# The pass without experts: bias rows off TensorE, fewer VectorE steps and a new order; ScalarE normalises in the combining stage

### What does this kernel compute?

```python
h = h + _L0_ffn_ref(_layernorm(h), ...)          # 8 experts, top 2, weighted sum ("combining")
# layer 1, retention: src = layernorm(h)
v = src @ wv.T + bv;  g = src @ wg.T + bg        # q, k likewise, 8 heads of 16
qk = einsum(q, k) + dm
qk = qk / maximum(abs(qk.sum(-1)), 1)
o = qk @ v
mu = o.mean(-1)                                  # per head
o = (o - mu) / sqrt(((o - mu)**2).mean(-1) + 1e-6)
o = silu(g) * o
o = o @ wo.T + bo
x = _ln(src + o, n0_g, n0_b, 1e-5)
hh = gelu(x @ fc1_w.T + fc1_b)                   # 512 wide
hh = _ln(hh, ln_ffn_g, ln_ffn_b, 1e-6) @ fc2_w.T + fc2_b
h = h + _ln(x + hh, n1_g, n1_b, 1e-5)
# layer 1, experts: xf = layernorm(h)
affinity = sigmoid(xf @ gate_w.T)                # 16 experts
sel = top_k(affinity + expert_bias, 3)
gating = sel_aff / (sel_aff.sum(-1) + 1e-9)
h = h + swiglu(xf @ shared_gate_up.T) @ shared_down.T + sum_k gating_k * expert_k(xf)
```

### What was edited?

The row products that added a bias on TensorE are gone: GpSimd adds `bo` to the stored source in the combining stage, and the second-norm constant becomes the per-channel bias of a second shifted copy `x1Tc` that ScalarE writes. In the combining stage ScalarE normalises the source and copies the output; GpSimd forms the denominators. In the pass VectorE has fewer steps: no denominators, no separate mean, no copies of the chosen numbers, and the weights are normalised once, ahead of the final sum. The order of the pass is another one on all engines. The diff is cut to its core (signals, tiles and packing of weights left out).

```diff
-                root(ve_r, rs_r, rvar_ok, rrstd_ok, 0)
-                pool.wait_ge(w_late.sem, 16)
-                for b in range(B):
-                    if b + 1 < B:
-                        root(ve_r, rs_r, rvar_ok, rrstd_ok, b + 1)
+                def root_source(b):
+                    need(pool, rvar_ok, b, 1)
+                    need(pool, src_ok, b - 2, 1)
+                    nc.gpsimd.tensor_tensor(rs_r[:, b % 2], ve_r[:], neghalf[:, 0:NC], ALU.pow).then_inc(rrstd_ok.sem, 1)
+                def add_biases(b):
                     need(pool, src_ok, b, 1)
...
                     nc.gpsimd.tensor_tensor(h3, h3, n1b.unsqueeze(1).broadcast_to([P, NC, D]), ALU.add).then_inc(biased.sem, 1)
+                    need(pool, srcT_full, b, 1)
+                    nc.gpsimd.tensor_tensor(src_st[:, b % NR, :], src_st[:, b % NR, :], bo, ALU.add).then_inc(src_biased.sem, 1)
+                def denominators(b):
+                    need(pool, o_ok, b, 1)
+                    q = o_st[:, b % NR, :].rearrange("p (c n) -> p c n", c=NC)[:, :, D:]
+                    nc.gpsimd.tensor_tensor(q, q, dsum, ALU.add).then_inc(den_step.sem, 1)
+                    pool.wait_ge(den_step.sem, 2 * b + 1)
+                    nc.gpsimd.tensor_tensor(q, q, q, ALU.mult).then_inc(den_step.sem, 1)
+                    pool.wait_ge(den_step.sem, 2 * b + 2)
+                    nc.gpsimd.tensor_scalar(q, q, 1.0, 1e-6 * HD * HD, ALU.max, ALU.mult).then_inc(den_ok.sem, 1)
+                root_source(0)
+                pool.wait_ge(w_late.sem, 16)
+                for s in range(B + NR):
+                    if s + 1 < B:
+                        root_source(s + 1)
+                    if s < B:
+                        add_biases(s)
+                    if s >= NR:
+                        denominators(s - NR)
...
+                def source(b):
+                    need(act, nm_ok, b, 1)
+                    if b >= NR:
+                        need(act, srcT_full, b - NR, 1)
+                        act.wait_ge(src_put[b % NR].sem, src_put[b % NR].at(b // NR, 0))
+                    for c in range(NC):
+                        last = nc.scalar.activation(src_st[:, b % NR, c * D:(c + 1) * D], h1(b, c), ACT.Identity, bias=nm_r[:, b % 2, c:c + 1], scale=rs_r[:, b % 2, c:c + 1])
+                    last.then_inc(src_ok.sem, 1)
+                def put(b):
+                    need(act, o_full, b, 1)
+                    if b >= NR:
+                        act.wait_ge(o_put[b % NR].sem, o_put[b % NR].at(b // NR, 0))
+                    nc.scalar.activation(o_st[:, b % NR, :], banks[7][:, 0:NC * OW], ACT.Copy).then_inc(o_ok.sem, 1)
+                need(act, y_ok, NT0, 0)
+                saved(act, y_saved, NT0, 2)
                 for s in range(B + NR):
+                    if s < B:
+                        source(s)
+                    if s >= NR:
+                        put(s - NR)
                     if s < B:
...
                     need(dve, rrstd_ok, b, 1)
-                    if b >= NR:
-                        need(dve, srcT_full, b - NR, 1)
-                        dve.wait_ge(src_put[b % NR].sem, src_put[b % NR].at(b // NR, 0))
-                    normalise(src_st[:, b % NR, :], b, mv_r, rs_r).then_inc(src_ok.sem, 1)
+                    need(dve, src_ok, b - 2, 1)
+                    nc.vector.scalar_tensor_tensor(nm_r[:, b % 2], mv_r[:, :, 0], -1.0, rs_r[:, b % 2], ALU.mult, ALU.mult).then_inc(nm_ok.sem, 1)
...
                     nc.vector.tensor_scalar(kv_st[:, b % NR, D:], bd8[:], ksum[:], None, ALU.mult).then_inc(kv_ok.sem, 1)
-                def put(b):
-                    need(dve, o_full, b, 1)
-                    if b >= NR:
-                        dve.wait_ge(o_put[b % NR].sem, o_put[b % NR].at(b // NR, 0))
-                    nc.vector.tensor_copy(o_st[:, b % NR, :], banks[7][:, 0:NC * OW]).then_inc(o_ok.sem, 1)
...
                     pool.sem_inc(waited.sem, 1)
+                    pool.wait_ge(token_ok.sem, token_ok.at(b, 1))
+                    pool.sem_inc(waited.sem, 1)
                     for n in range(first, last):
...
-                for s in range(B + 5):
+                for s in range(B + 4):
                     residual(s - 2)
                     root(s, ave, ars, avar_ok, arstd_ok)
-                    scatter(s - 4, 3, 6)
+                    scatter(s - 4, 0, 3)
                     root_rows(s - 2)
                     root(s - 1, fve, frs, lvar_ok, lrstd_ok)
+                    scatter(s - 4, 3, 6)
+                    root(s - 1, cve, crs, cvar_ok, crstd_ok)
                     scatter(s - 4, 6, NS1)
-                    root(s - 1, cve, crs, cvar_ok, crstd_ok)
-                    scatter(s - 3, 0, 3)
...
                         pe.wait_ge(oT_ok.sem, oT_ok.at(b, 1))
-                        nc.tensor.matmul(banks[0][:, 0:SP], ones[0:1, :], bo[0:1, :], start=True, stop=False, skip_group_check=True)
                         for c in range(NC):
-                            last = nc.tensor.matmul(banks[0][:, c * D:(c + 1) * D], oT[:, c * P:(c + 1) * P], wo, start=False, stop=True, skip_group_check=True)
+                            last = nc.tensor.matmul(banks[0][:, c * D:(c + 1) * D], oT[:, c * P:(c + 1) * P], wo, start=True, stop=True)
                         last.then_inc(wo_full.sem, 1)
...
                         pe.wait_ge(x1T_ok.sem, x1T_ok.at(b, 1))
-                        nc.tensor.matmul(banks[0][:, 0:SP], ones[0:1, :], c2[0:1, :], start=True, stop=False, skip_group_check=True)
+                        pe.wait_ge(x1Tc_ok.sem, x1Tc_ok.at(b, 1))
                         for c in range(NC):
-                            last = nc.tensor.matmul(banks[0][:, c * D:(c + 1) * D], x1T[:, c * P:(c + 1) * P], ident[:], start=False, stop=True, skip_group_check=True)
+                            last = nc.tensor.matmul(banks[0][:, c * D:(c + 1) * D], x1Tc[:, c * P:(c + 1) * P], ident[:], start=True, stop=True)
                         last.then_inc(back_full.sem, 1)
...
                                                  start=(f == 0), stop=(f == FC - 1))
+                def narrow_squares(b):
+                    if on(b):
+                        m = banks[3]
                         pe.wait_ge(ffsq_ok.sem, ffsq_ok.at(b, 1))
...
                     place(s - 4)
-                    widen(s - 1, 1)
+                    turn_hat(s - 1)
+                    widen(s - 1, 0)
                     shared_down(s - 4)
                     turn_back(s - 1)
+                    widen(s - 1, 1)
+                    turn_rows(s - 3)
                     widen(s - 1, 2)
...
                     widen(s - 1, 3)
-                    turn_rows(s - 3)
+                    shared_up(s - 3)
                     project(s)
                     route(s - 3)
-                    shared_up(s - 3)
                     narrow(s - 1)
-                    turn_hat(s)
-                    widen(s, 0)
+                    narrow_squares(s - 1)
...
                         need(act, fc1_full, b - 1, FC)
+                        nc.scalar.activation(x1T[:, 0:S], banks[0][:, 0:S], ACT.Identity, bias=n0b, scale=n0g).then_inc(x1T_ok.sem, 1)
+                def turned_shifted(b):
+                    if on(b):
+                        act.wait_ge(x1T_full.sem, x1T_full.at(b, 1))
                         need(act, back_full, b - 1, 1)
-                        nc.scalar.activation(x1T[:, 0:S], banks[0][:, 0:S], ACT.Identity, bias=n0b, scale=n0g).then_inc(x1T_ok.sem, 1)
+                        nc.scalar.activation(x1Tc[:, 0:S], banks[0][:, 0:S], ACT.Identity, bias=n0c[:], scale=n0g).then_inc(x1Tc_ok.sem, 1)
+                def number(b):
+                    if on(b):
+                        if b >= NX:
+                            act.wait_ge(put1[b % NX].sem, put1[b % NX].at(b // NX, 0))
+                        nc.scalar.activation(xr[:, b % NX, :, D], token1[:], ACT.Identity, bias=first1[:, b:b + 1]).then_inc(token_ok.sem, 1)
...
                     copy(s - 1, gsd[:], gve[:], gve_ok, gsd_ok, ACT.Sqrt)
-                    turned_hat(s - 2)
+                    expert_rows(s - 4)
                     gelu(s - 2, 0)
+                    turned_back(s - 2)
                     gelu(s - 2, 1)
-                    expert_rows(s - 4)
-                    turned_back(s - 2)
+                    turned_rows(s - 4)
                     gelu(s - 2, 2)
                     turned_out(s - 1)
+                    gelu(s - 2, 3)
                     normalise(s - 3, [x2[:, c, :] for c in range(NC)], [x2[:, c, :] for c in range(NC)], crs, cnm, cnm_ok, x2_ok)
-                    turned_rows(s - 4)
-                    gelu(s - 2, 3)
                     affinity(s - 4)
                     gelu_squares(s - 2)
+                    copy(s - 4, gate[:, 0:S], banks[5][:, 0:S], gu_full, silu_ok, ACT.Silu)
                     gates(s)
```

(94 more changed lines are left out.)

### What did one profiled run look like?

One profiled execution on the slowest core, in us unless ns is written; L12 is line 12 of the kernel. 1 busy time (PEld: TensorE's weight loads), 2 busy tenths in 40 slices (PEclk: granted clock), 3 DMA queues, 4 the chain that ended last, 5 costly groups with the idle time before them and its releaser, 6 DMA issues. The chain is left out here.

```text
span 1475.9 us, 24674 instructions
## 1 busy us (share of the span) xinstructions
PE 1138.9 (77%) x7166; PEld 833.6 (56%) x7166; DVE 887.6 (60%) x3725; ACT 778.3 (53%) x1646; POOL 643.7 (44%) x664
## 2 busy tenths in 40 slices
PE   6999989999727899857657899999999726767630
PEld 3454545455326899835445577777777625555520
DVE  3466767676553444449974467656675454555548
ACT  4988989888605566512221676757566412333210
POOL 1024242423332555432210137666666674777740
PEclk8999999999958999978998777756566658999975
DMA  3213221110134777734431111111100044666657
GB/s 118 71 55 130 71 65 42 56 42 29 52 113 146 217 224 229 225 109 127 139 104 39 46 34 52 55 39 54 38 23 23 27 118 139 182 181 184 177 167 233
DMA packets 101990, 154.22 MB, mean 104 GB/s; under 512 B 19136, under 2 KB 81168, under 8 KB 101600
## 3 DMA queue, kind: packets, MB, share of 16 engines
q1 hardware_dynamic: 80064, 120.01, 27.5%
q0 software_dynamic: 18176, 29.96, 6.1%
q10 hardware_dynamic: 3616, 2.66, 0.7%
HBM read 101.62 MB, written 50.85 MB: 103 GB/s over the span
## 5 line engine op out<-in xcount | busy, mean ns | idle before, releaser
L736 ACT ACTIVATE arena<-v_all,hq 128x325 f32<-128x325 f32 x656 | 302.3, 552 | 0.0
L1275 POOL DMA_INDIRECT xs_d<-xr,slot_u x144 | 155.9, 1083 | 45.9 <-issue 43.8
L1305 POOL DMA_INDIRECT y_d<-y_t,goal_u x152 | 146.9, 966 | 63.0 <-issue 38.5
L561 PE MATMUL bank<-arena,wa 128*32 128x325 f32 x1312 | 145.8, 450 | 0.0
L485 POOL DMA_INDIRECT y_d<-arena,goal_u x96 | 96.9, 1009 | 111.4 <-issue 81.3
L465 POOL DMA_INDIRECT xs_d<-xq,pos_u x96 | 100.1, 1043 | 36.7 <-issue 27.3
L1465 PE MATMUL bank<-w_t,h_t 128*128 128x128 f32 x304 | 53.6, 300 | 54.5 <-DVE h_t L1830 54.4
L668 PE MATMUL bank<-arena 128*128 128x128 f32 x768 | 93.5, 275 | 0.4 <-ACT arena L774 0.4
L456 POOL TENSOR_TENSOR rs<-ve,neghalf 128x3 f32<-128x3 f32 x16 | 14.1, 879 | 178.8 <-DVE ve L826 178.8
L668 PEld LDWEIGHTS bank<-arena 128*128 128x128 f32 x768 | 89.4, 192 | 0.7 <-ACT arena L774 0.7
L1369 PE MATMUL bank<-x1T,wl 128*128 128x325 f32 x128 | 77.0, 706 | 14.9 <-ACT x1T L1508 14.9
(11 more groups left out here) (315 smaller groups left out, 2925.2 us busy)
## 6 DMA issues: line engine op xcount, KB each, us to landing
arena<-in_w SPq DMA_DIRECT2D x48, 578.0 KB, 3.9
w_t<-in_w SPq DMA_DIRECT2D x76, 192.0 KB, 2.7
x_t<-xs_d SPq DMA_DIRECT2D x76, 131.0 KB
yg<-y_d SPq DMA_DIRECT2D x16, 576.0 KB, 5.1
v_all<-in_patches SPq DMA_DIRECT2D x16, 492.5 KB
arena<-xs_d SPq DMA_DIRECT2D x48, 130.0 KB
arena<-y_d SPq DMA_DIRECT2D x16, 384.0 KB, 3.4
o_d<-arena SPq DMA_DIRECT2D x16, 204.0 KB, 1.9
```

What stands on the lines that cost most here:

```text
L561: last = nc.tensor.matmul(bank[32 * j:32 * j + 32, 0:S], w2s[:, off:off + 32], th[:, (NQUAD * b + q) % NQ, n - first, :], start=False, sto ...
L736: last = nc.scalar.activation(th[:, (NQUAD * b + q) % NQ, n - first, :], hk[:, b % 2, :], ACT.Tanh, bias=hq[:, b % 2, GROUPS[n]:GROUPS[n] ...
L1275: pool.indirect_dma_start(xs1_d, at, xr[0:rows, b % NX, n // K1, :], None).then_inc(put1[b % NX].sem, 16)
L1305: pool.indirect_dma_start(y1_d, at, y_t[:, i % NYS, j * D:(j + 1) * D], None).then_inc(y1_saved[i % NYS].sem, 16)
```

### What were the times without the change?

| what | value |
|---|---|
| time, median of 3 runs | 1475.93 us (1470.03 to 1479.13) |
| profiled execution: time, span | 1477.77 us, 1475.9 us |
| TensorE, VectorE, ScalarE, GpSimd busy | 77%, 60%, 53%, 44% |
| combining stage, 720 to 755 us: TensorE, VectorE, ScalarE, GpSimd busy | 21.98, 32.87, 7.27, 8.47 of 35 us |
| granted clock there | 1.00 |
| granted clock, 1007.6 to 1022.0 us (one iteration of the pass) | 0.50 |
| granted clock, 1023.6 to 1028.4 us | 1.00 |
| scatter of the pass, L1275, 120 of them | 1084 ns each, 38.8 us idle before them |
| pass: first and last start of x1T (L1508), 16 sequences | 818.5 and 1148.2 us |

### Faster or slower?

The kernel now needs 4.8% less time.

The changed kernel takes 1406.47 us (median of 4 runs, 1400.59 to 1408.11) against 1477.18 us (4 runs) of the kernel before in the same comparison: a ratio of 0.9523, 95% interval 0.9480 to 0.9565. The profiled execution has a span of 1405.1 us against 1475.9 us, 70.8 us less. Where it went, by the start of named operations in the two traces. x1T is the transposed, normalised sequence that the wide products of the feed-forward part read; ScalarE writes it once a sequence, so that from one x1T to the next is one period of the pass. The statistics are those of the layer norm in the combining stage.

The account below looks back on a forecast made before the run. VectorE was taken to pace the combining stage, TensorE the pass, with GpSimd's bound next. 1475.9 - 15 (combining stage) - 52 (pass) - 1 (set-up) = 1408 us, 1380 to 1436 eight times in ten.

Parts of the forecast that it names:

- the mechanism of the pass: Pass without experts: waits lie almost wholly on TensorE, both bias rows of 1.57 us go, and the clock may return earlier.
- two wrong terms: Forecast savings of about 52 us in the pass and some 15 us in the combining stage.
- 1 in the set-up: Set-up ahead of the pass: gives 1 us.
- The main cause: Pass: if products using one array row keep TensorE's clock low, it comes back earlier without them; likeliest period 19.3 us.
- The term of the pass: Pass without experts: steady period falls from 23.9 to 19.3 us as likeliest, so the pass loses about 52 us.
- the clock as before: Pass: clock unchanged, both bias rows gone, one TensorE wait longer; period about 21.4 us, kernel about 1424 us.
- the bound of GpSimd: Pass: clock back earlier, GpSimd's nine scatters and six other operations hold the period at about 17.6 us; kernel about 1390 us.
- the two cases: Pass: clock as before, 21.4 us a period and 1424 us; or GpSimd's bound, 17.6 us and about 1390 us.
- The term of the combining stage: Combining stage: VectorE sets the pace and sheds work, period falls from 7 to about 6 us, some 15 us over 16 sequences.
- GpSimd's load: Combining stage: GpSimd gets four more short operations, about 5.3 us a sequence in all.
- The new order: Pass: lengthens one wait of TensorE, as ScalarE writes a second copy (0.62 us) ahead of x1T.
- The rival: Pass: longer wait and in-order queues keep TensorE at 1.2 GHz, period 25 us, kernel 1480 us; chance of slower 0.02.

### Why was the prediction right in its sum, and where two of its terms were wrong?

The forecast was 1408 us, and 1406.5 us was measured. The direction and the mechanism of the pass were right; that the sum is so close is luck, as two wrong terms offset each other. The forecast took 68 us off: 52 in the pass, 15 in the combining stage, 1 in the set-up. In the traces 70.8 us went: 74.4 in the pass and 4.3 in the set-up, while the combining stage with its way out took 3.8 us more and the rest 4.1 us more.

**The main cause, forecast and shown.** The forecast said that the two bias products of an iteration, which use one row of TensorE's array, might be what keeps its clock low, and that the clock would come back earlier without them. This is the main cause of the 4.8%. In the old kernel TensorE was busy 14.4 of 14.4 us from 1007.6 to 1022.0 us, at a granted clock of 0.50, which is 1.2 GHz. With those two products taken over all 128 rows, the same columns at the same places and nothing else changed, the kernel went from 1474.1 to 1414.1 us and the pass from 329.7 to 273.8 us. In that run the clock was low for at most 6.8 us of an iteration after the first, against 17.1 us in a steady iteration of the old kernel. With both left out of the old kernel (its result then lacks the two biases) it took 1403.0 us, a ratio of 0.9510 against 0.9523 of the whole change, so that all the rest of the change together gave nothing that the times show. With two one-row products of zeros put back into the changed kernel it took 1457.0 us, with the clock low for 10.2 us in most iterations. The Trainium skill, "TensorE: Matmul & The Clock Gate", section "What's actually happening", says that a monitor sets the clock by how busy the engine has recently been; by that rule, if busy means occupied, the clock should have risen in those 14.4 us, and the trace does not agree. The measurement decides: here it mattered how many rows the products used, not only that they ran.

**The term of the pass, too small.** The forecast took a period of 19.3 us, between 21.4 us with the clock as before and 17.6 us at the bound of GpSimd, and a loss of 52 us. The steady period is 17.7 us, and the mean one went from 22.0 to 17.0 us: 74.4 us. The bound itself was right: GpSimd's nine scatters and six other operations now are the chain of waits of an iteration. The step that failed was to split the difference between the two cases: with the clock low for 6.8 us in place of 17.1 us, TensorE, busy 45.4 of 50 us, does not need more time than GpSimd, and the bound is reached. Nor does 52 us follow from 19.3 us: that would be 69 us from the steady 23.9 us, and 40 us from the mean of 22.0 us; it lies halfway between the losses taken for the two cases.

**The term of the combining stage, wrong in sign.** The forecast was that the stage would lose 15 us, since three normalising operations and a copy, 1.97 us a sequence, leave VectorE and 0.16 us comes in. Over its 15 periods it lost 5.8 us (6.9 to 6.5 us a period), and its way out grew by 9.6 us. GpSimd's load was overestimated too, 5.3 us a sequence against 3.6 us measured, which cost nothing. Of the 1.81 us a period that should have left VectorE, 0.80 us came back in one operation that was held and 0.45 us as idle time, which leaves some 0.56 us, and 0.39 us was measured. Three things were missed:

- Of the 1.39 us of the normalising operations 0.55 us was not work. Single ones took 335 ns at the median and 885 ns at most; the group of three that holds a long one started 0.07 us after GpSimd's sum of a bias, as the rows behind this list show. Moving them to ScalarE left that hold-up on VectorE: the operation of 128 x 3 elements that came in, charged at 0.16 us, takes 0.96 us, because it starts 0.06 us after a sum of GpSimd and ends with it. With GpSimd's order changed so that no sum runs beside it, it takes 0.16 us, but GpSimd's sums then held the six operations of VectorE that add the experts' rows, 3.29 in place of 1.77 us, and the kernel came to a ratio of 0.9597, slower than the change. The Trainium skill, "SBUF — State Buffer", section "Who interferes with whom", says that a VectorE operation with two SBUF inputs and a GpSimd operation that reads SBUF exclude each other for the length of an instruction; the trace agrees, with 0.16 against 0.96 us, and with the operations that read PSUM, which take 1.48 us for three either way.
- The copy of the output had filled the time in which VectorE waits for GpSimd's reciprocal root of the variance. Without it VectorE idles 0.45 us there in a steady period.
- The end of the stage was not looked at. GpSimd now makes the last denominators, and 8.7 us of quiet follow its last operation before the next stage starts. Before the change GpSimd was done at 756.3 us, 13.9 us ahead of the next stage, so that this was hidden. With the last three denominators on VectorE the way out was 6.6 us shorter, and the kernel came to a ratio of 0.9485 (0.9456 to 0.9514), which overlaps the interval of the change.

The rows of the old kernel behind the first and the last point: all its normalising operations of the stage (ns, least, median and longest), one group of three beside a sum of GpSimd, GpSimd's last operation, and the first transfer of the next stage.

```profile
L830 DVE TENSOR_SCALAR arena<-h_all,mv_r,rs_r x48: 332/335/885, 651.4 to 755.1; 128x128 f32<-128x128 f32 x48
...
753.93 0.86 POOL L497 TENSOR_TENSOR h_all<-h_all,wl 128x384 f32<-128x384 f32 x1
754.00 1.39 DVE L830 TENSOR_SCALAR arena<-h_all,mv_r,rs_r 128x128 f32<-128x128 f32 x3
...
755.47 0.87 POOL L497 TENSOR_TENSOR h_all<-h_all,wl 128x384 f32<-128x384 f32 x1 [0.67 <-DVE arena L830]
...
770.22 0.32 SPq L1204 DMA_DIRECT2D o_in<-o_d  x1
```

**The new order.** The forecast charged it with a longer wait ahead of the first wide product, and so it is (1.23 us of idle time there in the changed kernel, 0.72 us in the old one); but with TensorE off the chain of waits this costs nothing. The order as a whole does not show in the time: with the old one put back the changed kernel took 1408.1 us, a ratio of 0.9546 (0.9513 to 0.9578) against 0.9523 (0.9480 to 0.9565).

**The rival.** That a longer wait and the in-order queues would keep the clock at 1.2 GHz throughout, with 1480 us, did not come about: the wait did get longer, but with the one-row products gone the clock was low for only 6.8 us in most iterations.

**Open.** Only one row and 128 rows were tried, and nothing between. What GpSimd does in its 8.7 us is not known. The products put back held zeros, those of the old kernel real biases; no run has zeros over all 128 rows, so that a part that the data may play is not separated.

### What carries over to other kernels?

Where TensorE is busy all the time and its clock stays at 1.2 GHz, look for products that use few rows, and try the same product over all 128 before anything is reordered: here two instructions an iteration were worth 4%. Before an operation moves away from VectorE, compare the median and the longest of its kind: here what it had spent held by GpSimd stayed behind, on the next operation that reads two tensors from SBUF, and moving GpSimd's sums only moved the hold-up. Before GpSimd gets the last operation of a stage, read how long after it the next stage begins.

### What did the runs show of the hardware that was not expected?

- One row against 128 rows, the same columns: 55.9 us of a 329.7 us pass. One such product costs 1.57 us at the low clock and 0.84 us at the full one.
- A VectorE operation on 128 x 3 elements takes 161 ns at the least and up to 959 ns beside a GpSimd sum of 128 x 384.
- 8.7 us of quiet between GpSimd's last operation and the next stage, with no engine and no transfer at work from about 770 to 776.9 us, and again 8.7 us in the three other runs in which GpSimd had the last operation; 2.5 us when VectorE had it.
